# Local attention on one core: the two softmax exps in front of the four mix copies in ScalarE's order

### What does this kernel compute?

```python
for i in range(DEPTH):                                   # 6 layers
    x = attn_layer(shift_tokens(x), Wqkv[i], ...) + x    # 16 heads of 64, windows of 32
    x = ffn_layer(shift_tokens(x), ...) + x
...
q = rotary(l2norm(q) * qs); k = rotary(l2norm(k) * ksc)
sim = einsum('bhwie,bhwje->bhwij', bq, bk2) * QK_SCALE   # window and the one before
sim = where(mask, -max, sim)
attn = softmax(sim, -1)
out = einsum('bhwij,bhwje->bhwie', attn, bv2)            # then @ Wo
```

### What does the change do?

ScalarE's two exps for tile n-1, which stood behind the four copies of the mix of tile n-2, now stand in front of them, directly behind the copy that carries the key window over. Their waits go with them. No other engine's instructions change.

```diff
@@ -1069,6 +1069,9 @@
                         wait(act, qk_placed, n - 1)
                         act.activation(kT[:, 1 - o, :, :, 0:WIN].rearrange("p c n t -> p (c n) t"),
                                        kT[:, o, :, :, P:].rearrange("p c n t -> p (c n) t"), ACT.Identity).then_inc(carried.sem, 1)
+                        for j in range(2):
+                            wait(act, subtracted, n - 1, j)
+                            act.activation(prob[:, 8 * j:8 * j + 8, :], prob[:, 8 * j:8 * j + 8, :], ACT.Exp).then_inc(exped.sem, 1)
                     if l2:
                         place(0)
                         place(1)
@@ -1078,10 +1081,6 @@
                     if l2:
                         place(2)
                         place(3)
-                    if l1:
-                        for j in range(2):
-                            wait(act, subtracted, n - 1, j)
-                            act.activation(prob[:, 8 * j:8 * j + 8, :], prob[:, 8 * j:8 * j + 8, :], ACT.Exp).then_inc(exped.sem, 1)
                     if prev and t == 3:
                         wait(act, f_norm_step, it - 1)
                         for k in range(TILES):
```

### Where does the old version spend its time?

One profiled execution on the slowest core, in us unless ns is written; L12 is line 12 of the kernel. 1 busy time (PEld: TensorE's weight loads), 2 busy tenths in 40 slices (PEclk: granted clock), 3 DMA queues, 4 the chain that ended last, 5 costly groups with the idle time before them and its releaser, 6 DMA issues. The chain is left out here.

```text
span 4661.2 us, 94992 instructions
## 1 busy us (share of the span) xinstructions
PE 3791.3 (81%) x32642; PEld 2894.4 (62%) x32642; DVE 3276.7 (70%) x6539; ACT 2983.8 (64%) x5852; POOL 2213.0 (47%) x2780
## 2 busy tenths in 40 slices
PE   5775888888888888888888888888888888888886
PEld 3453666666666666666666666666666666666664
DVE  7996766676676676676676676677676676677665
ACT  5563666666666666666666666666666666666665
POOL 2333545454445454445454455454455454455452
PEclk8997999999999999999999999999999999999998
DMA  1001000000000000000000000000000000000000
GB/s 45 0 0 33 21 0 0 0 1 4 22 0 0 0 1 4 22 0 0 0 1 4 22 0 0 0 1 4 22 0 0 0 1 4 3 0 0 0 0 19
DMA packets 29088, 27.30 MB, mean 6 GB/s; under 512 B 8596, under 2 KB 26306, under 8 KB 27618
## 3 DMA queue, kind: packets, MB, share of 16 engines
q1 hardware_dynamic: 28898, 24.85, 2.1%
HBM read 22.75 MB, written 2.10 MB: 5 GB/s over the span
## 5 line engine op out<-in xcount | busy, mean ns | idle before, releaser
L1130 POOL TENSOR_TENSOR b_qk<-b_qk,b_other 128x512 f32<-128x512 f32 x768 | 968.0, 1281 | 1486.8 <-DVE b_other L885 1486.8
L1137 POOL TENSOR_TENSOR b_qk<-b_qk,b_inv 128x512 f32<-128x512 f32 x768 | 776.6, 1042 | 526.8 <-DVE b_inv L923 526.8
L1227 PEld LDWEIGHTS b_mix<-b_y,b_wvo 128*128 128x128 f32 x6144 | 750.5, 203 | 129.8 <-ACT b_y L1019 125.4
L1227 PE MATMUL b_mix<-b_y,b_wvo 128*128 128x128 f32 x6144 | 786.9, 290 | 52.1 <-ACT b_y L1019 52.1
L1019 ACT ACTIVATE b_y<-b_mix 128x512 f32<-128x512 f32 x768 | 417.0, 595 | 519.0 <-PE b_mix L1197 517.8
L945 DVE TENSOR_REDUCE b_total<-b_prob 128x8 f32<-128x512 f32 x384 | 245.6, 681 | 601.1 <-ACT b_prob L1084 601.0
L1197 PE MATMUL b_mix<-b_probT,b_keys 64*128 64x256 f32 x3072 | 530.4, 407 | 156.0 <-ACT b_y L1019 150.9
L883 DVE TENSOR_TENSOR b_qk<-b_proj,b_table 128x512 f32<-128x512 f32 x768 | 525.4, 684 | 156.0 <-ACT b_sq L1001 153.3
L1197 PEld LDWEIGHTS b_mix<-b_probT,b_keys 64*128 64x128 f32 x3072 | 319.5, 186 | 343.1 <-ACT b_y L1019 261.8
L885 DVE TENSOR_TENSOR b_other<-b_proj,b_table 128x512 f32<-128x512 f32 x768 | 522.2, 680 | 0.0
L888 DVE TENSOR_REDUCE b_ss<-b_sq 128x8 f32<-128x512 f32 x768 | 486.7, 675 | 0.0
(11 more groups left out here) (218 smaller groups left out, 6410.5 us busy)
## 6 DMA issues: line engine op xcount, KB each, us to landing
b_wqk<-in_Wqkv_dram SPq DMA_DIRECT2D x6, 1024.0 KB, 5.2
b_wvT<-in_WvT_dram SPq DMA_DIRECT2D x6, 512.0 KB, 7.8
b_wo<-in_Wo_dram SPq DMA_DIRECT2D x6, 512.0 KB, 9.8
a_xin<-in_xT_dram SPq DMA_DIRECT2D x1, 2048.0 KB, 7.7
a_xtok<-in_x_dram SPq DMA_DIRECT2D x8, 256.0 KB, 6.8
out_dram<-c_tok SPq DMA_DIRECT2D x8, 256.0 KB, 2.3
b_wqk<-in_W_dram SPq DMA_DIRECT2D x6, 341.0 KB, 3.0
b_qk_scale<-in_qk_scale_dram SPq DMA_DIRECT2D x6, 128.0 KB, 5.1
```

Source lines behind the costliest of these rows:

```text
L1130: pool.tensor_tensor(qk[:, i, j, :], qk[:, i, j, :], other[:, j, :], ALU.add).then_inc(rope_summed.sem, 1)
L1137: pool.tensor_tensor(x, x, inv[:, i, 8 * j:8 * j + 8].unsqueeze(2).to_broadcast([P, 8, DH]), ALU.mult).then_inc(normed.sem, 1)
L1227: mm = pe.matmul(mix[:, 0, 0:P], wvo[:, 2 * c + h, :], y[:, c, h, :], start=(h == 0 and c == 0), stop=(h == 1 and c == PAIRS - 1))
```

### How fast was the old version?

| what | before |
|---|---|
| time, median of 3 | 4670.07 us |
| the profiled execution: its own time | 4663.03 us |
| the profiled execution: span | 4661.2 us |
| TensorE busy, matmul | 3791.3 us (81%) |
| VectorE busy | 3276.7 us (70%) |
| ScalarE busy | 2983.8 us (64%) |
| GpSimd busy | 2213.0 us (47%) |
| mean granted TensorE clock | 0.960 of full speed |
| ScalarE idle ahead of the mix copies (L1019) | 519.0 us |
| VectorE idle ahead of the softmax sum (L945), ended by the exp | 601.0 us |
| TensorE idle ahead of the mix matmuls (L1197), ended by the mix copies | 150.9 us |

### What was expected?

The prediction took the TensorE and ScalarE chain of mixes, copies, `map_heads` and transposes as the bound. Later copies cost 4.05 us per sequence and layer, times 48 about 194 us, giving 4864 us, range 4810 to 4920 us.

### What happened to the run time?

| what | before | after |
|---|---|---|
| time, median of 3 | 4670.07 us | 5094.15 us (5060.24 to 5114.71) |
| profiled execution, span | 4661.2 us | 5058.4 us |
| mean granted TensorE clock | 0.960 | 0.914 |
| TensorE at half clock, 2 x (1 - clock) x span | 373 us | 870 us |
| TensorE matmul busy | 3791.3 us | 3934.7 us |

The change makes the kernel slower: the ratio to the time before is 1.09, with a 95% interval of 1.0826 to 1.0974, or 424 us more. The work is the same. The clock row is worked out from the two levels of the granted clock, full and half, so a mean of 0.914 over 5058.4 us means 870 us at the half level. The profiled execution of the changed kernel is the fastest of its three: it is 397 us longer than the profiled one before, where the medians are 424 us apart.

What follows compares the result with a forecast made beforehand.

Steps and rivals of the forecast that it cites:

- the chain of mix, copies, mix, copies, `map_heads` and transposes: TensorE and ScalarE set the pace; TensorE waits 0.68 us for first copies, 0.27 us for last, none before the transposes.
- The gain that was left off the path: VectorE's wait for the exp, 601.0 us in all, goes away, but its next addition needs `map_heads` done anyway.
- The waiting: Copies behind the exps start later: 0.5, 0.5, 0.35 and 2.7 us at t = 0 to 3, about 194 us in all.
- the forecast's term: At t = 3 the subtractions end only at 2754.90 us, so the copies begin 2.7 us later.
- may also cost some granted clock: Longer TensorE gaps at t = 3 might lower the clock (0.76 in one such stretch); no size, only a longer upper range.
- The strongest way to the other side: VectorE's late weighing holds each transposition and next tile; freeing it 2 us earlier gives about 4600 us; faster 0.03.

### Why was the prediction right in its direction and wrong in its size?

The change made the kernel 424 us slower (4670 to 5094 us). Two causes of nearly equal size make this up. ScalarE's copies of the mix, which TensorE waits for, now stand behind two exps that wait for VectorE: 202 us more waiting in the trace. The longer gaps on TensorE then lower its granted clock from 0.960 to 0.914, which costs about as much again: filling the gaps with matmuls of constants gave the changed kernel 210 us and the kernel before 25 us.

- **What bounds the kernel.** The prediction named the chain of mix, copies, mix, copies, `map_heads` and transposes. This held: at t = 1 the gap grew from 0.68 to 1.22 us, and all later links moved with it. But they did not all keep their length: `map_heads`, 3.84 us at full clock, took about 5.5 us in 52 of the 96 tiles t = 0 and 1 of the changed kernel, and in none before.
- **The gain that was left off the path.** It said that the early softmax frees VectorE for nothing, because its next addition needs `map_heads`. This held: VectorE now waits 567.1 us ahead of that addition.
- **The waiting.** Its sum was 4.05 us for each sequence and layer, 194 us in all. The trace has 202 us more waiting ahead of the mix matmuls. By tile it is 0.55, 0.51, 0.31 and 2.78 us for t = 0 to 3, where 0.5, 0.5, 0.35 and 2.7 us were forecast. With the exps early at t = 3 alone and the gaps filled, the kernel stood 129 us above the filled kernel before. That it is so close to the 130 us of the forecast's term (2.7 us times 48) is partly luck, as it had 38 us less at half clock, which can hide up to 19 us.
- **The step that failed: the clock was left out of the sum.** The prediction said that longer TensorE gaps at t = 3 "may also cost some granted clock" and let it stretch the upper side of the range by 56 us only. It was the second half of the result, about 185 to 220 us: 185 us by the difference of what the fillers gave, 222 us as what the waiting leaves of 424 us. In the two profiled executions, which are 397 us apart, the waiting leaves 195 us, and TensorE's busy time grew by about 204 us for the same matmuls. The half-clock time went from 373 to 870 us there, and half of the 497 us more is 249 us, an estimate of the most that it can cost.
- **Where the clock was lost.** The prediction looked for it at t = 3 alone. With the exps early at t = 3 alone the kernel took 4863 us, with 133 us of the 194 us as waiting. With them early at t = 0 to 2 alone it took 4859 us, with only 76 us of the 190 us as waiting. So half a microsecond or less in each of three tiles cost more clock, about 115 us, than 2.8 us in one, about 60 us. The traces show one reason: at t = 3 there was less left to lose. In the kernel before, `map_heads` already ran slow (over 4.2 us instead of 3.84 us) in 33 of its 48 tiles t = 3, and with the longer gap in all 48. At t = 0 and 1 it ran slow in none before, and in 50 of 96 with the exps early there. At t = 2 it ran slow in one tile of 48.
- **The strongest way to the other side**, a chain held by VectorE's late weighing, did not show in any run: each kernel with early exps was slower than the same one without them, filled or not.

The Trainium skill says, in "TensorE: Matmul & The Clock Gate", section "HAM oscillation — how this bites in real kernels", that long enough waits for data between bursts of matmuls drop the array to half rate again, and that the loss is the throttled time times one half. By that rule the loss is 249 us, an estimate from the 497 us more at half clock. The runs agree in kind and lie somewhat under it, at 185 to 222 us. TensorE is idle in a part of the throttled time, which may be the reason; no run shows it.

What stays open is why a given gap lowers the clock and another does not. In the kernel before, `map_heads` behind the same 1.82 us gap at t = 3 took 3.84 us in the tile that the prediction read, but ran slow in 33 tiles of 48; the tile read was one of the other 15. Behind gaps of about 1.2 us at t = 0 and 1 it ran slow in about half of the tiles, and behind 0.68 us in none. The runs tell the sum and the shares, not the rule for one place.

### What carries over to other kernels?

On an in-order engine, an instruction that waits for a late producer must not stand ahead of ones whose inputs are ready and whose results the pacing engine awaits. When a change adds gaps on a TensorE that is busy four fifths of the time, price the lost clock beside the waiting: here it was about as much again as the 202 us of waiting, and it came from gaps longer by half a microsecond as well as from long ones. Matmuls of constants in the gaps tell the two apart, if the kernel before gets them too. Read more than one tile: here one row of `map_heads` showed the full clock, and two thirds of the rows like it did not.

### What did the runs show of the hardware?

Extra matmuls made a kernel faster. Without any other change, fillers took the kernel before from 4668.61 to 4643.58 us (ratio 0.9949, 0.9932 to 0.9966), and the changed one from 5094.15 to 4883.97 us.

VectorE's weighing product (L950) became slower where it moved to: 717 ns each before, 1135 ns each after. It now runs beside GpSimd's products (L1136), which went from 1042 to 1126 ns. At t = 1 GpSimd's four products run from 2815.84 to 2820.33 us, and L950 from 2818.66 to 2820.87 us. It cost no time here, as VectorE waits for `map_heads` afterwards. The Trainium skill, "SBUF — State Buffer", section "Who interferes with whom", says that a VectorE instruction with two inputs in SBUF contends with a GpSimd instruction that reads SBUF. The rows agree with it; no run here took the two apart.
